# The last column of a published vector: turned on DVE and stored as rows

**Profile.** The page is one execution under the profiler, slowest core; times in us unless marked ns, Lnnn a source line. Parts: engine busy times, 40 slices in busy tenths (PEclk is TensorE's granted clock), DMA queues, the critical chain, the costliest instruction groups (busy, mean ns, idle before and its releaser), DMA issues. The chain is left out here.

```text
span 272.7 us, 3287 instructions
## 1 busy us (share of the span) xinstructions
PE 236.7 (87%) x1170; PEld 197.6 (72%) x1170; DVE 193.8 (71%) x311; ACT 90.1 (33%) x189; POOL 71.1 (26%) x73
## 2 busy tenths in 40 slices
PE   6779999998999999990699999999999999999100
PEld 6667888776798897890588988888888889768000
DVE  0788878979758274365956447997997997999541
ACT  1678745764234035003224512602702602100000
POOL 2130000092023200000000004266166166266552
PEclk9999999999999999999599999999999999999955
DMA  5947638860999976699481264120000000000010
GB/s 172 423 176 223 180 83 243 163 197 23 301 265 302 221 44 33 263 288 282 141 237 29 13 191 108 25 62 14 10 14 14 10 16 19 7 19 19 19 52 11
DMA packets 14826, 33.49 MB, mean 123 GB/s; under 512 B 4829, under 2 KB 9244, under 8 KB 14814
## 3 DMA queue, kind: packets, MB, share of 16 engines
q1 hardware_dynamic: 13022, 31.59, 42.8%
q0 software_dynamic: 1648, 1.74, 2.8%
q10 hardware_dynamic: 144, 0.00, 0.0%
HBM read 32.61 MB, written 0.71 MB: 122 GB/s over the span
## 5 line engine op out<-in xcount | busy, mean ns | idle before, releaser
L945 PE MATMUL U<-A_hi,L_lo 128*128 128x512 f32 (+3 forms) x321 | 120.3, 375 | 9.8 <-DVE L_hi L722 8.9
L946 PE MATMUL U<-A_lo,L_hi 128*128 128x512 f32 (+3 forms) x321 | 118.4, 369 | 0.0
L947 PE MATMUL U<-A_hi,L_hi 128*128 128x512 f32 (+3 forms) x321 | 118.4, 369 | 0.0
L945 PEld LDWEIGHTS U<-A_hi,L_lo 128*128 128x128 f32 (+1 forms) x321 | 59.6, 186 | 21.3 <-DVE L_hi L722 8.9
L947 PEld LDWEIGHTS U<-A_hi,L_hi 128*128 128x128 f32 (+1 forms) x321 | 59.3, 185 | 10.6
L946 PEld LDWEIGHTS U<-A_lo,L_hi 128*128 128x128 f32 (+1 forms) x321 | 59.6, 186 | 10.1
L760 DVE CUSTOM_DVE_ANT_0 V<-prod,vec_bc 128x1354 f32<-128x1354 f32 (+1 forms) x22 | 35.8, 1628 | 28.0 <-DMA prod<-in_adj_dram 18.7
L405 POOL DMA_INDIRECT gathered<-g_scratch,index x24 | 29.8, 1241 | 93.1 <-DVE index L848 82.5
L451 ACT ACTIVATE LT<-LT,s 128x128 f32<-128x128 f32 x80 | 24.3, 390 | 34.2 <-DVE LT L666 34.2
L510 ACT ACTIVATE L_hi<-LT 128x1536 fp32r<-128x1536 f32 x8 | 11.9, 1488 | 67.5 <-DVE LT L709 57.8
L405 POOL DMA_INDIRECT h<-g_scratch,index x20 | 22.6, 1132 | 32.5 <-DVE index L848 27.9
(11 more groups left out here) (133 smaller groups left out, 179.9 us busy)
## 6 DMA issues: line engine op xcount, KB each, us to landing
prod<-in_adj_dram SPq DMA_DIRECT2D x28, 677.0 KB, 7.3
row_stage<-in_adj_dram SPq DMA_DIRECT2D x32, 160.0 KB, 6.1
vec_bc<-vec_scratch SPq DMA_DIRECT2D x3, 677.0 KB, 5.6
row_stage<-in_adj_dram SPq DMA_DIRECT2D x2, 677.0 KB, 6.4
prod<-in_adj_dram SPq DMA_DIRECT2D x4, 338.5 KB
gathered<-g_scratch,index POOLq DMA_INDIRECT x24, 2.4
y_out<-in_x_dram SPq DMA_DIRECT2D x1, 320.0 KB
g_scratch<-h POOLq DMA_DIRECT2D x1, 320.0 KB, 5.2
```

The costliest lines, as they stand in the source:

```text
L945: mm.matmul(o, lo, A_hi[:, k, c0:c1], start=(k == 0), stop=False)
L946: mm.matmul(o, hi, A_lo[:, k, c0:c1], start=False, stop=False)
L947: return mm.matmul(o, hi, A_hi[:, k, c0:c1], start=False, stop=False)
```

**Timings so far.**

| | before |
|---|---|
| median of 3 runs | 272.41 us |
| the profiled execution's own time | 274.44 us |
| its span | 272.7 us |
| PE busy | 236.7 us (87%) |
| DVE busy | 193.8 us (71%) |
| ACT busy | 90.1 us (33%) |
| POOL busy | 71.1 us (26%) |
| idle of DVE ahead of the second product (L760), until `vec_bc` landed | 8.2 us |
| idle of DVE ahead of the first ranking (L835) | 7.2 us |
| idle of PE at L945, until DVE's L722 | 8.9 us in 2 waits |
| DMA, issue to landing, of `vec_bc`<-`vec_scratch` | 5.6 us median of 3 |

**Reference program.**

```python
def _laplacian(A):
    d = jnp.sum(A, axis=-1)
    dinv = 1.0 / jnp.sqrt(d)
    return A * dinv[:, None] * dinv[None, :]

# x: (1354, 64), A: (1354, 1354), theta: (2,), all float32; k = 4
S = _laplacian(A)
t = sigmoid(theta)
S = I + S * t[0] + (S @ S) * t[1]
S = _laplacian(S)
rank = argsort(argsort(-S, axis=-1), axis=-1)
S = S * where(rank < k, 1.0, 0.0)
out = x + (S @ relu(layernorm(x))) @ W.T + b
```

**Modification.**

`vec_cols` becomes 32 columns wide, cleared once at the start. After the copy into it DVE transposes each 32x32 block of it into `vec_turned`, so that the last tile's column (column 10) of each block lies in one partition. The second transfer of `store_vector` then takes partitions 10, 42, 74 and 106 of `vec_turned`, 32 elements each, in place of one element of each of the 128 partitions. It waits for a semaphore of its own.

```diff
-        vec_cols = sb("vec_cols", [P, NT])
+        vec_cols = sb("vec_cols", [P, G])
+        vec_turned = sb("vec_turned", [P, G])
...
                 sp.wait_ge(vec_ready, v + 1)
                 sp.dma_start(vec_dram[0:MAIN].rearrange("(p k) -> p k", k=FULL),
                              vec_cols[:, 0:FULL]).then_inc(vec_stored, 16)
-                sp.dma_start(vec_dram[MAIN:NT * P].rearrange("(p k) -> p k", k=1),
-                             vec_cols[:, FULL:NT]).then_inc(vec_stored, 16)
+                sp.wait_ge(last_turned, v + 1)
+                sp.dma_start(vec_dram[MAIN:NT * P].rearrange("(b i) -> b i", i=G),
+                             vec_turned[FULL:P:G, :]).then_inc(vec_stored, 16)
...
+            v.memset(vec_cols[:, :], 0.0)
             v.memset(deg[:, :], 1.0).then_inc(cleared, 1)
...
-                v.tensor_copy(vec_cols[:, :], col).then_inc(vec_ready, 1)
+                v.tensor_copy(vec_cols[:, 0:NT], col).then_inc(vec_ready, 1)
+                dve.wait_ge(vec_ready, n + 1)
+                v.transpose(vec_turned[:, :], vec_cols[:, :]).then_inc(last_turned, 1)
```

More of the change, by code:

```diff
@@ L169, in poly_graph_kernel @@
         vec_ready, vec_stored, vec_in = sem("vec_ready"), sem("vec_stored"), sem("vec_in")
-        mv_done = sem("mv_done")
+        mv_done, last_turned = sem("mv_done"), sem("last_turned")
         slot_freed, V_ready, top_ready, index_ready, weight_ready = (
```

**Predicted.** DVE's waits for broadcasts shrink by 5 us at the second and 6 us at the third handover, 11 us in sum; PE caps the gain at 5 + 5.2 = 10.2 us: 272.4 - 10.2 = 262.2 us, range 259.0 to 267.0.

**Outcome.** Run time went down by 4.9%.

The changed kernel takes 258.89 us (median of 4 runs, 258.12 to 260.1), the one before 272.4 us (median of 4, 271.36 to 273.25): a ratio of 0.951, 95% interval 0.9459 to 0.956, and 13.5 us less. The two profiled executions lie 15.2 us apart (spans of 272.7 and 257.5 us); the one before was 2.0 us above its median.

The account below looks back on a forecast made before the run.

Parts of the forecast that it names:

- The landing of the new store: Store of four 128 B packets before each broadcast: lands in about 1.5 us, 6.2 us less per handover.
- The reason for it: Why the last column's store lands late (7.7 us): its 128 packets of 4 B, where four packets should take about 1.5 us.
- a rival in which a small store has a fixed cost: Last store keeps its 7.7 us whatever its packets: 272.9 us, no gain; any result within 1% had chance 0.05.
- The second handover: Vector to broadcast before the second product, DVE idle 8.20 us: 5 us less, as the broadcast will overlap a tile load.
- The third handover: Vector to broadcast before the first ranking, DVE idle 7.25 us: 6 us less, leaving 1.2 us of wait.
- The cap by PE: At the last chunk on DVE, PE's last matmul limits the gain to about 5 + 5.2 us = 10.2 us.
- DVE behind the third handover: DVE from there to the end: full, so it moves by the sum of 11 us.
- The added work on DVE: Added copy of 32x32 blocks at the handovers: small, some 0.2 us, and SP waits a little for it.
- The first handover: First vector through DRAM to a broadcast: not waited for, so no gain counted.

**Why the prediction was right in its direction and too small in its size.**

The prediction said 262.2 us with a range from 259.0 to 267.0; the measured 258.89 us lies 0.1 us below it. It forecast 10.2 us less and 13.5 us less were measured.

**The main cause.** DVE puts three vectors into DRAM by two stores each and reads each back as a broadcast. At two of these three handovers it waited for the broadcast, and each ended with a store of 128 neighbouring elements of 4 B that completed 7.6 us or more after its issue. The new store, four rows of 128 B, completes in 1.6 us. With the old store put back and everything else of the change kept, the kernel took 275.23 us against 273.4 us before. With a store of 128 neighbouring elements added to the changed kernel it took 275.82 us, and with the same 128 elements at a pitch of 64 B only 261.14 us.

**The landing of the new store** was taken as 1.5 us, like the store of ten columns. It was 1.6 us. Right.

**The reason for it** was left as the number of packets, against a rival in which a small store has a fixed cost. Neither holds. The store of ten columns, 128 packets of 40 B, completed in 1.4 us, as did 128 packets of 4 B at a pitch of 64 B; 32 neighbours of 4 B took 3.1 to 3.3 us and 128 of them 7.8 to 8.2 us. The cost is that of neighbouring writes of a few bytes to DRAM. That the forecast came out all the same was luck in this part: four rows of 128 B avoid such neighbours as well as the packets.

**The second handover was under-sized, and this is the step that failed.** The prediction took 6.2 us less for the store and cut it to 5 us, since the broadcast would now overlap with a tile load issued just ahead of it. It measured 6.95 us less (14.81 to 7.86 us from the copy to the first use). The store's share was right, 6.13 us up to the issue of the broadcast. The overlap cost nothing new: from issue to first use the broadcast took 5.69 us instead of 6.51. It had overlapped with that load before, too, because the old store had held the load back. The DMA views of the load alone, its time from issue to landing last, before and then after:

```profile
prod<-in_adj_dram SPq DMA_DIRECT2D x1, 677.0 KB, 12.1
```

```profile
prod<-in_adj_dram SPq DMA_DIRECT2D x1, 677.0 KB, 4.7
```

Between the load's issue and the broadcast's, from 99.60 to 106.80 us, the DMA engines moved 36 GB/s, some 0.26 MB of the load's 0.69 MB (an estimate: 7.2 us at this rate). The rest fell into the broadcast's time. After the change they moved 290 GB/s in a stretch that holds the load and the broadcast. Windows of before, then of after (the last number is GB/s, the one ahead of it the DMA share):

```profile
99.60:106.80 7.20, 6.63 (x36) 5.42 (x35) 4.65 (x5) 3.75 (x8) 0.00 (x0) 1.00 1.10 36
106.80:113.30 6.50, 6.50 (x30) 5.26 (x29) 0.00 (x0) 1.77 (x7) 0.00 (x0) 1.00 0.74 268
```

```profile
98.70:105.40 6.70, 6.70 (x42) 6.24 (x41) 4.73 (x6) 3.18 (x6) 0.00 (x0) 1.00 0.83 290
```

**The third handover** was taken as 6 us less and gave 7.05 us: DVE's wait of 7.25 us went whole, and the transpose added 0.2 us. The store gave 6.06 us of it, as forecast. The other 0.99 us is a term that the prediction didn't have: the broadcast itself landed 4.6 us after its issue instead of 5.6, and so just before DVE was free. It did so in every trace: 4.4 to 4.6 us at this handover without a slow store ahead of it, 5.1 to 6.0 us with one. The reason was not tested.

**The cap by PE was the right mechanism with a wrong size.** The prediction let PE come forward by the 5 us of the second handover and added the 5.2 us between PE's end and DVE's last chunk, 10.2 us in all. PE's last matmul came 10.0 us earlier (252.76 to 242.76 us), and 10.0 + 5.2 us is the 15.2 us by which DVE's last chunk came earlier in the trace. Of the 10.0 us, 9.0 are PE's wait of 8.64 us for DVE, which went whole, and the little by which PE was ahead already. The other 1.0 us lies inside the tile behind this wait and goes with the clock, a term that the prediction put at nothing: after 8.64 us of idle time PE ran at a mean granted clock of 0.62 of full for 4 us, and after the change it kept 2.4 GHz. In the four traces with such a dip that tile took 21.5 to 22.9 us, in the three without it 20.5 to 20.6 us. That the cap exists is shown by the kernel with the new store at the third handover alone: it took 269.7 us against 273.4, its DVE waited 4.6 us for PE in the last chunks, and from the first ranking to the last chunk it needed 100.4 us instead of 98.0. With the new store at the second handover alone it took 266.62 us, PE was done 6.8 us before DVE's last chunk, and DVE was last.

**DVE behind the third handover** was taken as busy to the end. Ahead of the last chunk it also stood idle for 2.8 us before the change, waiting for gathers that GpSimd issues, and for 1.4 us of this kind and 1.7 us for PE after it. From the first ranking to the last chunk this makes 98.0 and 98.7 us, so PE's cap took some 0.7 us of what DVE had gained.

**The added work on DVE** was taken as 0.2 us; the transpose took 0.21 us each time. With the old store put back the kernel was 1.9 us slower than before (ratio 1.0069, 1.0027 to 1.011), which is more than that. In its trace 1.3 us of this are a later completion of the old store at the two handovers (8.69 and 8.00 instead of 7.73 and 7.64 us); the reason stays open.

**The first handover** was counted as nothing. DVE didn't wait for its broadcast in either trace. The copy of the second vector stood at 97.5 and 97.2 us in the two traces without a slow store at the first handover and at 98.1 to 100.8 us in the four with the old one. But it stood at 95.8 us, the earliest of all, in the kernel with the added store of neighbouring elements. So no gain of it is shown.

In sum, DVE came to its first ranking 15.9 us earlier in the trace: 14.0 us from the two handovers, where the prediction had 11, and 1.9 us from the stretches of work ahead of them, which vary by that much from trace to trace. 15.2 us of it reached the last chunk, where DVE now waits for PE. The median's 13.5 us is smaller mainly because the profiled execution of the kernel before was 2.0 us above its median.

**What to carry to other kernels.**

Where a column of one value per partition goes to contiguous DRAM, look at the time from issue to landing of that store by itself, not at its bytes or packets: turned into a few rows of 128 B (0.21 us on DVE) it landed in 1.6 instead of 7.7 us. If a load is queued behind a slow store, look how late the load lands before you charge an overlap to the shorter store: here it landed in 4.7 instead of 12.1 us, and the handovers gave 0.8 and 1.0 us more than the store. When a wait of one engine is removed at two places, follow the other engine to the end too: with the third handover alone shortened, DVE's way from the first ranking to the last chunk was 2.3 us longer behind PE, with both shortened 0.7 us.

**What the runs showed of the hardware that was not expected.**

- 128 writes of 4 B complete in 7.8 to 8.2 us when they are neighbours in DRAM and in 1.4 us one per 64 B; 8 B neighbours take 2.9 to 4.0 us, 16 B neighbours 1.4 to 1.9 us, and 128 of 4 B into SBUF, one per partition, 1.7 us. What makes them wait behind the DMA engines wasn't tested.
- This cost isn't visible as busy time: with the queues empty the old store's packets ended at 148.1 us and its completion was seen at 154.6 us.
- A tile load queued behind the slow store suffers with it. In the kernel with the extra neighbouring store it landed 12.9 us after its issue, and 5.0 us with the extra store at a pitch of 64 B. In the first the DMA engines moved 36 GB/s while the store was open, at a share of 0.97; in the second 276 GB/s at 0.82, in a stretch that also holds the broadcast's transfer. A high DMA share alone thus says little about how much moves. The windows, first side by side, then one per 64 B:

```profile
97.40:105.60 8.20, 8.20 (x49) 7.55 (x48) 4.72 (x5) 4.70 (x13) 0.00 (x0) 1.00 0.97 36
```

```profile
98.80:105.40 6.60, 6.60 (x40) 6.05 (x39) 4.70 (x5) 3.11 (x7) 0.00 (x0) 1.00 0.82 276
```

- The broadcast behind the slow store lands later too, though it is issued only when the store is complete: at the third handover 5.6, 6.0, 5.9 and 5.1 us from issue to landing in the four traces with a slow store there, 4.6, 4.6 and 4.4 us in the three without.
